# PSUM banks for the sequences that run alone in a decoder of attention, mixing and experts

**Trace summary.** One profiled execution on the slowest core, in us unless ns is written; L12 is line 12 of the kernel. 1 busy time (PEld: TensorE's weight loads), 2 busy tenths in 40 slices (PEclk: granted clock), 3 DMA queues, 4 the chain that ended last, 5 costly groups with the idle time before them and its releaser, 6 DMA issues.

```text
span 1511.1 us, 33917 instructions
## 1 busy us (share of the span) xinstructions
PE 1391.4 (92%) x13590; PEld 786.0 (52%) x13590; DVE 1287.0 (85%) x1969; ACT 1039.4 (69%) x1888; POOL 451.4 (30%) x519
## 2 busy tenths in 40 slices
PE   7888989999999999999989878999999999989997
PEld 5564555463464554554443444555555555555654
DVE  7999999989699888969797899986889898969743
ACT  3445375674856847675787689996899798979431
POOL 3433052413432513222332340341241413132310
PEclk8999999999999999999999999999999999999999
DMA  6313123201102011002310003202112020202020
GB/s 227 108 57 99 43 65 90 59 16 43 37 15 79 16 40 45 17 2 71 112 47 30 15 2 130 61 2 47 47 29 53 24 74 2 61 1 47 15 57 28
DMA packets 52940, 76.04 MB, mean 50 GB/s; under 512 B 7728, under 2 KB 22576, under 8 KB 52272
## 3 DMA queue, kind: packets, MB, share of 16 engines
q1 hardware_dynamic: 52784, 73.87, 17.1%
HBM read 38.98 MB, written 9.44 MB: 32 GB/s over the span
## 4 chain that ended last, share of the span: by engine, by line
PE 48%; DVE 32%; ACT 10%; issue 6%; POOL 2%; DMA 1%; ACTq 0%; DVEq 0%; POOLq 0%
PE bank L202 17%; PE bank L1195 5%; DVE mix_NM L1084 5%; DVE ssm_HS L1554 3%; PE bank L997 3%; PE bank L538 3%; PE bank L1221 2%; PE bank L546 2%; PE bank L526 2%; PE bank L982 2%; DVE ssm_HS L1560 2%; PE bank L561 2%; PE bank L957 1%; PE bank L499 1%; DVE attn_NM L687 1%
## 5 line engine op out<-in xcount | busy, mean ns | idle before, releaser
L1057 ACT ACTIVATE mix_P<-bank 128x512 f32<-128x512 f32 x256 | 142.4, 604 | 44.3 <-PE bank L982 43.7
L1084 DVE TENSOR_REDUCE mix_NM<-bank 128x2 f32<-128x512 f32 x256 | 162.9, 683 | 7.4 <-PE bank L957 6.9
L1313 POOL TENSOR_TENSOR ffn_room<-ffn_room 128x512 f32<-128x512 f32 x64 | 93.8, 1467 | 239.0 <-ACT ffn_room L1252 177.8
L737 POOL TENSOR_SCALAR_AFFINE_SELECT cross_P<-cross_P 128x256 f32<-128x256 f32 x128 | 89.9, 712 | 234.7 <-ACT cross_P L646 234.6
L1554 DVE TENSOR_TENSOR_SCAN ssm_HS<-ssm_DA,ssm_DD 128x1024 f32<-128x1024 f32 x64 | 150.6, 2353 | 3.1 <-ACT ssm_DD L1505 1.6
L737 POOL TENSOR_SCALAR_AFFINE_SELECT attn_P<-attn_P 128x256 f32<-128x256 f32 x128 | 85.5, 680 | 198.9 <-ACT attn_P L646 198.8
L1502 ACT ACTIVATE ssm_DA<-ssm_Z,A_T 128x255 f32<-128x255 f32 x256 | 111.7, 499 | 2.6 <-DVE ssm_HS L1554 2.1
L1925 PE MATMUL bank<-ident 128*128 128x256 bf16 x712 | 104.3, 286 | 0.5 <-DVE XR L719 0.5
L646 ACT ACTIVATE attn_P<-bank 128x384 f32<-128x384 f32 x128 | 64.0, 500 | 43.4 <-PE bank L527 43.2
L646 ACT ACTIVATE cross_P<-bank 128x384 f32<-128x384 f32 x128 | 62.5, 488 | 41.3 <-PE bank L527 41.0
L1560 DVE TENSOR_TENSOR ssm_HS<-ssm_HS,ssm_CS 128x1024 f32<-128x1024 f32 x64 | 81.7, 1276 | 1.0
(11 more groups left out here) (404 smaller groups left out, 4025.4 us busy)
## 6 DMA issues: line engine op xcount, KB each, us to landing
attn_stack<-attn_P SPq DMA_DIRECT2D x96, 128.0 KB, 2.5
cross_stack<-cross_P SPq DMA_DIRECT2D x96, 128.0 KB, 2.4
ffn_room<-f_gate SPq DMA_DIRECT2D x4, 1024.0 KB, 5.4
XR<-x SPq DMA_DIRECT2D x8, 512.0 KB, 7.1
ffn_room<-f_up SPq DMA_DIRECT2D x4, 1024.0 KB, 5.4
ffn_room<-f_down SPq DMA_DIRECT2D x4, 1024.0 KB, 5.7
x_mid<-XR SPq DMA_DIRECT2D x8, 512.0 KB, 3.0
XR<-x_mid SPq DMA_DIRECT2D x8, 512.0 KB, 3.8
```

The costliest lines, as they stand in the source:

```text
L737: nc.gpsimd.affine_select(out=diagonal, in_=diagonal, compare_op=ALU.is_ge, fill=0.0, base=0, pattern=[[0, 2], [1, P]], channel_multiplier ...
L1057: nc.scalar.activation(self.p[h % 8], bank[b4[h % 2]][:, :], ACT.Exp, scale=HD2 ** -0.5).then_inc(s["p_ready"], 1)
L1084: nc.vector.tensor_reduce(self.nm[:, t, 16 * i + 2 * g:16 * i + 2 * g + 2], bank[b4[u % 3]][:, :].rearrange("p (c k) -> p c k", c=2), AX.X ...
L1313: nc.gpsimd.tensor_tensor(self.inter[q % 2][:, 512 * (g % 2):512 * (g % 2) + 512], self.sg[g % 2], self.up[g % 2], ALU.mult).then_inc(s["i ...
```

**Starting point.**

| what | value |
|---|---|
| median of 3 executions | 1515.82 us (1512.69 to 1517.13) |
| the profiled execution's own time | 1512.86 us |
| its span | 1511.1 us |
| PE busy | 1391.4 us (92%) |
| DVE busy | 1287.0 us (85%) |
| ACT busy | 1039.4 us (69%) |
| POOL busy | 451.4 us (30%) |
| ACT exponential of the first attention's heads (L646) | 128 times, 500 ns |
| the same of the last attention | 128 times, 488 ns |
| chain that ended last | PE 48%, DVE 32%, ACT 10%, issue 6% |

**Reference program.**

```python
x = x + L0_attn(layernorm(x), Wq, bq, Wk, bk, Wv, bv, Wo, bo)    # 16 heads of 32, causal
x = x + L0_xattn(layernorm(x), ctx, ctx)                         # the "mix" block
x = x + L0_ffn(layernorm(x), w_gate, w_up, w_down)               # quantised feed-forward
x = x + L1_attn(layernorm(x), Wx, Wg, bg, Wo, A, Dp)             # a scan, "ssm"
x = x + L1_xattn(layernorm(x), ctx, Wq, Wkv_expand, Wout)        # "cross": 16 heads of 32, causal
x = x + L1_ffn(layernorm(x), W, gate_w, A, B)                    # "lora": experts

def L1_ffn(x, W, gate_w, A, B):      # x: rows x 512; 8 experts of rank 16
    out = x @ W.T
    probs = softmax(x @ gate_w.T)
    w, idx = top_k(probs, 2)
    wmat = (w / sum(w)) spread over the 8 experts * 16.0
    h = einsum('th,erh->etr', x, A)
    return out + einsum('etr,eor->to', h * wmat, B)
```

**Patch.**

- `Attention` gets `wide`, a sequence and a list of banks: in that sequence head h goes to bank `banks[h % len(banks)]` instead of always the same one. For the first attention it is sequence 0 with banks 0, 3 and 4; for the last it is the last sequence with banks 4, 0, 1 and 3.
- In the last sequence the experts put the second tile's transposed rows into bank 3, and the two sums into banks 0 and 1. The products of the rows with `f_w` come ahead of the wait for the gated experts (`hw_ready`), and only the products with `f_b` come behind.
- In the gates, the factor 16 and the product with the reciprocal become one instruction, for every sequence.
- The last sequence is stored in two halves, each as soon as its tile is done.
- The lists of turns are the same as before, so every turn now runs the piece that stands at its place in the new order.

```diff
@@ -402,6 +403,10 @@
                                 "r_ready": self.r_ready, "spread_ps": self.spread_ps, "on_ready": self.on_ready,
                                 "oh_ready": self.oh_ready, "ot_ready": self.ot_ready, "y_ps": self.y_ps,
                                 "bias_done": self.bias_done, "x_done": self.x_done}
+
+            def head_bank(self, n, h):
+                alone, banks = self.wide
+                return banks[h % len(banks)] if n == alone else self.b[0]
 
             def pool_setup(self, pool):
...
@@ -514,7 +519,7 @@
                 for h in range(H1 + 3):
                     if h < H1:
                         yield
-                        b = self.b[0]
+                        b = self.head_bank(n, h)
                         if h == 0:
                             pe.wait_ge(self.rest_ready, self.rest)
                             pe.wait_ge(self.stack_in, 16 * 12 * (n + 1))
@@ -643,7 +648,7 @@
                         act.wait_ge(self.st_ps, m + 1)
                         if m >= 8:
                             act.wait_ge(self.pv_done, (m - 8) // 4 + 1)
-                        nc.scalar.activation(self.p[h % 8][:, :], bank[self.b[0]][:, 0:S + P], ACT.Exp,
+                        nc.scalar.activation(self.p[h % 8][:, :], bank[self.head_bank(n, h)][:, 0:S + P], ACT.Exp,
                                              scale=HD1 ** -0.5).then_inc(self.p_ready, 1)
                     if h >= 8 and h % 4 == 0:
                         yield
@@ -1602,8 +1607,8 @@
         class Experts:
 
 
-            def __init__(self, st, b, x, f_w, f_ag, f_b, first_choice):
-                self.b, self.x = b, x
+            def __init__(self, st, b, alone, x, f_w, f_ag, f_b, first_choice):
+                self.b, self.alone, self.x = b, alone, x
                 self.f_w, self.f_ag, self.f_b, self.first_choice = f_w, f_ag, f_b, first_choice
                 self.xn = sb(st, "lora_XN", [P, TT, D])
                 self.xt = Split(sb(st, "lora_XH", [P, DC, S], F16), sb(st, "lora_XL", [P, DC, S], F16))
...
@@ -1617,18 +1622,25 @@
                          "hwh_ready", "hwt_ready", "y_ps", "x_done")
                 self.s = {part: sem(f"lora_{part}") for part in names}
 
+            def bank_of_rows(self, n, t):
+                return self.alone[0] if n == B - 1 and t else self.b
+
+            def bank_of_sum(self, n, t):
+                return self.alone[1 + t] if n == B - 1 else self.b
+
             def pe(self, pe, banks, n):
                 s, b = self.s, self.b
                 xt = lambda k, t: self.xt.view(lambda t_: t_[:, k, t * P:(t + 1) * P])
                 for t in range(TT):
                     yield
                     pe.wait_ge(self.norm.xn_ready, TT * n + t + 1)
-                    banks.take(b)
+                    rb = self.bank_of_rows(n, t)
+                    banks.take(rb)
                     for c in range(DC):
-                        last = nc.tensor.transpose(bank[b][:, c * P:(c + 1) * P], self.xn[:, t, c * P:(c + 1) * P],
+                        last = nc.tensor.transpose(bank[rb][:, c * P:(c + 1) * P], self.xn[:, t, c * P:(c + 1) * P],
                                                    ident[:])
                     last.then_inc(s["xt_ps"], 1)
-                    banks.read_by(b, s["xt_ready"], TT * n + t + 1)
+                    banks.read_by(rb, s["xt_ready"], TT * n + t + 1)
                 for t in range(TT):
                     yield
                     at = t * (ER + E)
@@ -1641,6 +1653,11 @@
                                                                 for k in range(DC)])
                 last.then_inc(s["ag_ps"], 1)
                 banks.read_by(b, s["hw_ready"], n + 1)
+                if n == B - 1:
+                    for t in range(TT):
+                        for half in range(2):
+                            yield
+                            self.pe_rows(banks, n, t, half)
                 yield
                 pe.wait_ge(s["hw_ready"], n + 1)
                 banks.take(b)
@@ -1649,16 +1666,23 @@
                 last.then_inc(s["hwt_ps"], 1)
                 banks.read_by(b, s["hwt_ready"], n + 1)
                 for t in range(TT):
-                    for half in range(2):
-                        yield
-                        if half == 0:
-                            banks.take(b)
-                        product(bank[b][:, :], [(xt(k, t), self.f_w.view(lambda t_: t_[:, k, :]))
-                                                for k in (2 * half, 2 * half + 1)], start=(half == 0), stop=False)
+                    if n < B - 1:
+                        for half in range(2):
+                            yield
+                            self.pe_rows(banks, n, t, half)
                     pe.wait_ge(s["hwt_ready"], n + 1)
-                    product(bank[b][:, :], [(self.hwt.view(lambda t_: t_[:, t * P:(t + 1) * P]), whole(self.f_b))],
+                    product(bank[self.bank_of_sum(n, t)][:, :],
+                            [(self.hwt.view(lambda t_: t_[:, t * P:(t + 1) * P]), whole(self.f_b))],
                             start=False).then_inc(s["y_ps"], 1)
-                    banks.read_by(b, s["x_done"], TT * n + t + 1)
+                    banks.read_by(self.bank_of_sum(n, t), s["x_done"], TT * n + t + 1)
+
+            def pe_rows(self, banks, n, t, half):
+                sb_ = self.bank_of_sum(n, t)
+                if half == 0:
+                    banks.take(sb_)
+                product(bank[sb_][:, :], [(self.xt.view(lambda t_: t_[:, k, t * P:(t + 1) * P]),
+                                           self.f_w.view(lambda t_: t_[:, k, :]))
+                                          for k in (2 * half, 2 * half + 1)], start=(half == 0), stop=False)
 
             def act(self, act, n):
                 s, b = self.s, self.b
@@ -1670,7 +1694,8 @@
                     yield
                     act.wait_ge(s["xt_ps"], TT * n + t + 1)
                     nc.scalar.copy(self.xt.high[:, :, t * P:(t + 1) * P],
-                                   bank[b][:, :].rearrange("p (c k) -> p c k", c=DC)).then_inc(s["xh_ready"], 1)
+                                   bank[self.bank_of_rows(n, t)][:, :].rearrange("p (c k) -> p c k", c=DC)
+                                   ).then_inc(s["xh_ready"], 1)
                 yield
                 act.wait_ge(s["ex_shift"], n + 1)
                 nc.scalar.activation(self.ex[:, :, :], self.ex[:, :, :], ACT.Exp).then_inc(s["ex_ready"], 1)
@@ -1688,7 +1713,8 @@
                     yield
                     cols = slice(t * P, (t + 1) * P)
                     dve.wait_ge(s["xh_ready"], TT * n + t + 1)
-                    nc.vector.tensor_tensor(self.xt.low[:, :, cols], bank[b][:, :].rearrange("p (c k) -> p c k", c=DC),
+                    rows = bank[self.bank_of_rows(n, t)][:, :].rearrange("p (c k) -> p c k", c=DC)
+                    nc.vector.tensor_tensor(self.xt.low[:, :, cols], rows,
                                             self.xt.high[:, :, cols], ALU.subtract).then_inc(s["xt_ready"], 1)
 
                 def step(ins):
@@ -1723,8 +1749,7 @@
                 step(nc.vector.tensor_tensor(t2, ex, pick1, ALU.mult))
                 step(nc.vector.reduce_sum(m1, t2, AX.X))
                 step(nc.vector.reciprocal(m2, m1))
-                step(nc.vector.tensor_scalar(m2, m2, 16.0, None, ALU.mult))
-                step(nc.vector.tensor_tensor(wm, t2, wide(m2), ALU.mult))
+                step(nc.vector.scalar_tensor_tensor(wm, t2, 16.0, wide(m2), ALU.mult, ALU.mult))
                 yield
                 for t in range(TT):
                     last = nc.vector.tensor_tensor(
@@ -1738,7 +1763,8 @@
                 for t in range(TT):
                     yield
                     dve.wait_ge(s["y_ps"], TT * n + t + 1)
-                    nc.vector.tensor_tensor(x[:, t, :], x[:, t, :], bank[b][:, :], ALU.add).then_inc(s["x_done"], 1)
+                    nc.vector.tensor_tensor(x[:, t, :], x[:, t, :], bank[self.bank_of_sum(n, t)][:, :], ALU.add
+                                            ).then_inc(s["x_done"], 1)
 
         XR = [sb(top, f"XR{i}", [P, TT, D]) for i in range(5)]
         row = lambda n: XR[n % 5]
@@ -1757,7 +1783,8 @@
             attn = Attention("attn", (0, 1, 2), row, wq, wk, wv, wo, (
                 xn, split_buffer(l0, "attn_X", [P, DC, S]), sb(l0, "attn_V", [P, TT, H1, HD1]), sb(l0, "attn_NM", [P, TT, 32]),
                 sb(l0, "attn_NQ", [32, 2, S], F16)[:, 0, :], sb(l0, "attn_stack", [P, 2, H1, S], F16),
-                sb(l0, "attn_P", [P, 8 * (S + P)]), sb(l0, "attn_RC", [P, S]), RowNorm(l0, "attn", xn)), bq, bk, bv, bo)
+                sb(l0, "attn_P", [P, 8 * (S + P)]), sb(l0, "attn_RC", [P, S]), RowNorm(l0, "attn", xn)), bq, bk, bv, bo,
+                wide=(0, (0, 3, 4)))
             mix = Mixing(l0, (3, 4, 5), row)
             gate16 = sb(l0, "gate16", [P, DC, I], BF16)
             up16 = sb(l0, "up16", [P, DC, I], BF16)
```

(18 more changed lines are left out.)

**Estimate beforehand.** The prediction took DVE's quantisation to bound the start, and the PE, ACT, PE chain the last heads, with PE bounding the projection behind. Gains of 2.7 + 4.5 + 0.5 = 7.7 us gave 1508 us, range 1503.5 to 1513.5.

**Effect.** Change in run time: -0.45%.

The kernel after takes 1509.74 us (median of 14 executions, 1507.46 to 1513.76); the kernel before, measured beside it, 1516.77 us (14 executions, 1512.69 to 1520.34). The ratio is 0.9955, with a 95% interval of 0.9946 to 0.9963: 7.0 us, or 0.45%, faster.

The account below looks back on a forecast made before the run.

Parts of the forecast that it names:

- the last attention's heads: Last attention: four banks remove the wait for the exponential, 2.7 us less, and the projection behind moves up as much.
- the experts of the last sequence: End of the kernel: last sequence's additions end at 1502.2 instead of 1506.7, 4.5 us less, including 1.4 from the second transpose.
- storing by halves: End of the kernel: storing a half instead of the whole gives perhaps 0.5 us.
- PE's own work: Last attention's heads: PE's work at the pitch of the matmuls estimated at 14 of 17 us, filler matmuls included.
- the last head's mask: Last attention: the wait for the mask before the last value products stays; no separate size given.
- the two transposes of the last sequence: Last sequence's experts: second transpose no longer waits for the first tile's split, starting about 1486.4 instead of 1487.85, 1.4 us less.
- The low clock behind the gates: Last sequence's experts: part of the gain is the clock; first 15 products took 0.8 us more than the next 15.
- The first attention: Start of the kernel: DVE's quantisation carries the chain; more banks let PE and ACT run ahead, nothing gained at the end.
- The feared loss of 10 us: Start stage: POOL's masks collide with DVE's quantisation, costing 10 us, ending at 1518 us; chance of slower 0.04.

**Why the prediction was right.**

Forecast were 1508 us and a gain of 7.7 us, from three places at the end of the kernel (2.7 us from the last attention's heads, 4.5 from the experts of the last sequence, 0.5 from storing by halves) and none at its start. Measured are 1509.74 us and 7.0 us (ratio 0.9955, 0.9946 to 0.9963).

**Main cause: the experts of the last sequence.** With the experts' part of the change alone the kernel took 1509.68 us (ratio 0.9949 to before, 0.993 to 0.9969); with only the last attention's heads spread over banks 1517.18 us and with only the first attention's 1517.29 us, both indistinguishable from the 1516.91 us of before. The experts give 5.1 to 5.8 us of the chain in single profiles, within the interval of the measured 7.2 us (0.993 to 0.9969, that is 4.7 to 10.6 us): 3.5 to 4.2 us between the expert products and the last addition, 0.9 us at the two transposes, and 0.7 us of store. The interval of that time is wide (5 executions), so the 7.2 us do not say that the experts give more than the chain shows.

**What those 3.5 to 4.2 us consist of.** From the end of the expert products to the end of the last addition it took 15.1 us before (15.7 in two other kernels with the same code there) and 11.6 after.
- 1.1 to 1.7 us are PE's clock. While the gates were worked out PE stood idle for 2.2 us, and behind that the granted clock was 0.50, the lower of its two levels (1.2 GHz), for some 3 us; 15 products took 4.23 to 5.11 us instead of 3.43. With four more turns of filler matmuls in the idle time, and nothing else changed, the clock stayed at 1.00, the stage took 14.1 us and the kernel 1513.93 us (ratio to before 0.9989, 0.9979 to 0.9999).
- 1.4 us are the banks, with about 0.2 of the fused gate step in them (two DVE instructions made one): the sums in banks of their own need not wait for the split of the transposed experts, nor the second for the first addition. With the banks but with the products behind the gates the stage took 12.7 us at a clock of 1.00, against 14.1, and the kernel 1511.23 us.
- 1.1 us are the order, products ahead of the gates: 12.7 against 11.6. With PE busy through the gates, the fused step no longer stands on the chain in the kernel after; it counts only where the products wait for the gates.

By the Trainium skill ("TensorE: Matmul & The Clock Gate", section "Wait — 56ns, not 53.3ns?"), matmuls of 512 columns follow each other every 427 ns at the lower clock and every 216 ns at the higher. The trace agrees: in the kernel before they began at 1497.93, 1498.36 and 1498.78 us, 0.42 to 0.43 apart, at a granted clock of 0.50, and at 1500.07 and 1500.29 us, 0.22 apart, at 1.00; in the kernel with the products behind the gates 15 took 3.24 us, 0.216 each.

**The step that was mis-sized: the last attention's heads.** Four banks were to take 2.7 us out of the stage; they took out 1.5 (22.1 to 20.6 us). The forecast took the heads' stretch down to PE's own work, some 14 of 17 us, as if the exponential alone caused PE's idle time. In the kernel after the same stretch is 15.65 us (17.1 before), and PE is busy 14.43 of it: its own work was sized well, and the missing 1.2 us are idle time. Of that 0.73 us are a wait in the experts of the last sequence but one, whose second transpose waits for the split of the first in their one bank; with a second bank for that transpose as well the stage took 20.0 us, 0.6 less. Another 0.39 us are the wait for the last head's mask, which the forecast named and left no room for. In the times even the 1.5 us do not show: 1517.18 us with these heads alone beside 1516.91 before, and 1509.74 us with the whole change beside 1509.68 with the experts alone. That 6.7 us of stages and a forecast of 7.7 lie so near the measured 7.0 does not confirm this term.

**A smaller one: the two transposes of the last sequence.** The second was to start 1.4 us earlier, right behind the first. It starts 0.6 us earlier (1.53 us after the first instead of 2.15), since two filler turns, 0.87 us, stand between the two in PE's list and are now on the chain; the stage gained 0.9. Fillers that used to fall into a wait cost their full length once the wait is gone; another 3.1 us of them lie among the products, as the forecast had it. No run here leaves them out.

**What held.** The end of the experts was forecast at 4.5 us less, the 1.4 included, and came at 4.4 (0.9 + 3.5). That is partly luck: the transposes gave 0.5 less than forecast, and the rest 0.4 more (3.5 instead of 3.1). The low clock behind the gates was named in the forecast, with 0.8 us for 15 products; it was worth 1.1 to 1.7. The store of a half was put at 0.5 us and gave 0.7. The first attention was expected to give nothing, as DVE carries that stretch, and gave nothing: its heads finished in 17.1 instead of 18.5 us, and PE then waited 1.58 instead of 0.74 us for a reciprocal that stands on DVE behind the quantisation. The feared loss of 10 us there did not come; 1.0007 (0.9993 to 1.0022) leaves room for some 3 us at most.

**What to carry to other kernels.**

Ask of a PSUM bank not only who writes it next but which unrelated work stands behind its reader: here one bank for transposes, gates and sums made 24 row products wait for a split, and half of them for an addition as well, on which they don't depend. Where an engine works its list in order, count fillers and neighbours' waits as work once the wait that hid them goes. More banks for a stage beside an engine that is full (DVE at the start, 20.59 of 21 us) gave nothing, though the stage itself became 1.4 us shorter.

**What the runs showed of the hardware that was not expected.**

- An idle time of PE of 2.2 us in the gates was followed by a clock of 0.50 in all three kernels that had the experts of before unchanged, though not always at the same place. In the kernel before it stood at 0.50 from 1496.0 us on, ahead of the next wait of PE; in the two others it fell behind a second idle time of 0.49 us, the wait for the split. With the banks but the products behind the gates, after an idle time of 2.0 us and no second one, it stayed at 1.00. Why it stayed there is open: that kernel was profiled once.
- The start showed the same. With the first attention's heads over three banks PE waited 2.30 us for a mask, until about 78 us; in the kernel after the clock was then 0.50 from about 78.8 to 82.1 us, and in the kernel with these heads alone it stayed at 1.00 until a second wait of 2.08 us and was 0.50 from about 86.5 to 89.9. Before, with waits of 1.56 and 0.74 us there, it was 1.00 throughout.
- PE need not stand idle just before the clock falls: in the kernel before it was busy in every microsecond from 1429 to 1449 and the clock was 0.50 from 1441.2 to 1448.0. The same fall lasted 6.8 us in six kernels and 3.4 in two, which is worth 1.3 us and follows nothing in their code that the runs show.
- The fall behind the gates cost between 1.1 and 1.7 us, depending on whether it began while PE was waiting anyway (first products in 4.23 us) or with the products (5.11 us).
- Kernels with the same code up to there reached the last addition of the scan block at 1418.7, 1422.7 and 1424.2 us. A gain of 7 us is of that size, and one pair of profiles shows it only stage by stage.
- POOL's masks took 1.24 to 1.28 us on average beside most of DVE's quantisation, and 0.41 us in the last sequence's attention, where DVE was busy 6.76 of 18 us. Two that ran beside the quantisation's reduction (at 66.78 and 67.71 us in the kernel before) took 0.41 us as well. The Trainium skill ("GPSIMD Engine Reference", section "1. Specifications") names interfaces to SBUF that GpSimd shares with VectorE, with contention beside VectorE instructions in a 2-port mode or with two SBUF inputs. The trace agrees in that the same mask takes three times as long there and is not slowed beside the reduction, which has one input; which of the other instructions do it no run here shows.
